# Order of the weight blocks, masks and token tiles at the start of a masked linear layer with a low-rank expert layer behind it

**Profile.** The page is one execution under the profiler, slowest core; times in us unless marked ns, Lnnn a source line. Parts: engine busy times, 40 slices in busy tenths (PEclk is TensorE's granted clock), DMA queues, the critical chain, the costliest instruction groups (busy, mean ns, idle before and its releaser), DMA issues.

```text
span 2116.7 us, 29074 instructions; the slowest of 8 cores (2085.3 to 2116.7 us)
## 1 busy us (share of the span) xinstructions
PE 1946.6 (92%) x11074; PEld 1026.0 (48%) x11074; DVE 779.7 (37%) x1551; ACT 524.5 (25%) x1433; POOL 84.2 (4%) x155
## 2 busy tenths in 40 slices
PE   0488889999999999968999998999999999999896
PEld 0377877444444444434474444444446444444342
DVE  5556444434044233767345654300005132100154
ACT  0012131111111133334324254221111111111144
POOL 2000000000010000000000000000000000000000
PEclk9799999999999999988999999999999999999998
DMA  9993939886388754798557898554424798749785
GB/s 133 171 173 59 168 62 155 146 149 124 54 153 145 167 152 150 185 229 205 160 113 195 213 232 211 117 102 82 84 58 125 194 237 226 191 86 204 189 282 210
DMA packets 90377, 332.94 MB, mean 157 GB/s; under 512 B 13824, under 2 KB 50688, under 8 KB 70016
## 3 DMA queue, kind: packets, MB, share of 16 engines
q0 software_dynamic: 25584, 167.45, 47.2%
q1 hardware_dynamic: 23184, 132.16, 17.9%
q10 hardware_dynamic: 41472, 31.48, 4.8%
HBM read 416.71 MB, written 81.79 MB: 236 GB/s over the span
## 4 chain that ended last, share of the span: by engine, by line
PE 75%; DMA 12%; DVE 7%; issue 3%; ACT 2%; ACTq 0%; DVEq 0%; POOL 0%; SPq 0%; POOLq 0%
PE ps L767 69%; DMA misc<-x 7%; PE ps L744 3%; DMA stga<-evs 2%; PE ps L779 2%; DMA ring<-bw 2%; DVE xT L1083 1%; DVE xT L1010 1%; DVE bst L1087 1%; ACT evs L870 1%; DVE misc L1079 1%; ACT ps L872 1%; DMA misc<-wtn 1%; PE ps L731 1%; ACT junk L803 0%
## 5 line engine op out<-in xcount | busy, mean ns | idle before, releaser
L767 PE MATMUL ps<-ring,xT 128*128 128x512 bf16 (+2 forms) x8576 | 1623.8, 350 | 59.1 <-DVE ring L947 31.1
L767 PEld LDWEIGHTS ps<-ring,xT 128*128 128x128 bf16 x8576 | 802.7, 99 | 850.5 <-issue 75.9
L870 ACT ACTIVATE evs<-ps 128x512 bf16<-128x512 f32 (+2 forms) x288 | 151.2, 525 | 1188.4 <-PE ps L767 573.4
L767 PE MATMUL ps<-misc,xT 128*128 128x257 bf16 (+1 forms) x1024 | 176.5, 333 | 10.8 <-DVE misc L989 10.6
L872 ACT ACTIVATE ps<-ps 128x512 f32<-128x512 f32 (+2 forms) x304 | 158.6, 522 | 0.0
L947 DVE TENSOR_SCALAR ring<-ring,bm 128x512 bf16<-128x512 bf16 (+1 forms) x264 | 74.4, 359 | 218.7 <-DMA ring<-wtw 217.7
L926 DVE TENSOR_REDUCE msum<-reg 128x2 f32<-128x2048 bf16 x48 | 109.1, 2284 | 104.0 <-DMA reg<-mk 104.0
L767 PEld LDWEIGHTS ps<-misc,xT 128*128 128x128 bf16 x1024 | 101.8, 100 | 81.1 <-issue 11.4
L1183 DVE TENSOR_SCALAR misc<-xT,sst 128x2048 f32<-128x2048 bf16 x16 | 20.5, 1283 | 265.8 <-DMA y<-misc 265.6
L1113 DVE COPY sst<-ps 128x28 f32<-128x28 f32 x16 | 3.0, 186 | 297.2 <-PE ps L744 297.2
L803 ACT ACTIVATE junk<-misc,sst 128x1024 bf16<-128x1024 f32 x64 | 73.5, 1149 | 147.8 <-DMA misc<-x 125.7
(11 more groups left out here) (104 smaller groups left out, 630.8 us busy)
## 6 DMA issues: line engine op xcount, KB each, us to landing
ring<-bw POOLq DMA_DIRECT2D x29, 2048.0 KB, 18.4
misc<-x SPq DMA_DIRECT2D x64, 512.0 KB, 8.7
ring<-wtw POOLq DMA_DIRECT2D x15, 2048.0 KB, 20.1
reg<-mk POOLq DMA_DIRECT2D x48, 512.0 KB, 7.3
y<-misc SPq DMA_DIRECT2D x24, 1024.0 KB, 11.7
xT<-xp POOLq DMA_DIRECT2D x16, 1024.0 KB, 60.1
xT<-stga SPq DMA_DIRECT2D x16, 1024.0 KB, 8.8
x1s<-xT SPq DMA_DIRECT2D x16, 1024.0 KB, 12.2
```

The lines of the kernel that those rows point to most:

```text
L767: ins = pe.matmul(b[:, 0:ow], lhsT(t, k), w[:, (k - k0) * sw:(k - k0) * sw + ow], start=(k == 0), stop=(k == KC - 1 and not low))
L870: sc.activation(out, p, AF.Copy, accum_out=acol[:, col:col + 1])
```

**Timings so far.**

| what | value |
|---|---|
| time, median of 3 runs (lowest, highest) | 2119.75 us (2115.17, 2452.86) |
| profiled execution: its time, its span | 2118.25 us, 2116.7 us |
| TensorE matmul busy | 1946.6 us, 92% of the span |
| VectorE, ScalarE busy | 779.7 us (37%), 524.5 us (25%) |
| DMA moved, mean over the span | 332.94 MB, 157 GB/s |
| ScalarE pass over 128x1024 with a sum | 1149 ns mean, 64 of them |
| VectorE sum of one mask piece (128x2048) | 2284 ns mean |

**Reference program.**

```python
# x: (16384, 4096) float32; LN: layer norm over the last axis, eps 1e-5
block = mask.reshape(128, 32, 128, 32).sum(axis=(1, 3)) > 0       # mask: (4096, 4096) int32
wm    = weight * repeat32x32(block)
x1    = x + LN(LN(x) @ wm.T)                                      # layer A
xf    = LN(x1)
logit = xf @ gate_W.T                                             # 28 experts, top 2, softmax
h     = einsum('nd,erd->ner', xf, lora_A) * gates * 2.0           # rank 8
y     = x1 + LN(xf @ base_W.T + einsum('ner,eor->no', h, lora_B)) # layer B
```

**Change tried.** There are four narrow blocks, all 256 wide. The masks of blocks 0 and 1 (pieces 0 to 7) and their weights are loaded ahead of all token tiles; the sixteen tiles then follow in a row, and after them come the masks and the weights of blocks 2 and 3. FIRST keeps to that order: blocks 0 and 1 over all tiles, then block 2, then block 3. ScalarE instead of VectorE sums mask pieces 4 to 11: 4 to 7 before its first eviction, 8 to 11 after evictions of the last tile of block 0 and the two that follow. Pieces from 8 on use two shared buffers instead of sixteen places in xT. The first block comes from the host with its two columns of ones, as two contiguous loads. In the transition between the layers, transposes, squares and maskings stand at other places in their engines' orders; evictions of layer A are numbered 16 fewer, since one narrow block is gone.

```diff
 BANKS = 8
-WIDTHS = [256, 256, 128, 128, 256]
-NARROW = len(WIDTHS)
...
-        a.append(Job(sum(WIDTHS[:j]), nw, j, [(n, 0, 32)], ALL))
+    for j in range(NARROW):
+        a.append(Job(j * NW, NW, j, [(n, 0, 32)], ALL))
...
-    last_misc = JA[9].pieces[0][0]
-    slot_of = [MISC_SLOT, 0, 1, 1, 2]
+    last_misc = JA[8].pieces[0][0]
+    slot_of = [MISC_SLOT, 0, 1, 2]
...
-FIRST = """k0 0.0 n0 1.0 n1 0.1 2.0 n2 1.1 3.0 n3 2.1 4.0 3.1 n4 5.0 4.1 n5 6.0 5.1 n6
-7.0 6.1 n7 8.0 7.1 n8 9.0 8.1 n9 9.1 0.2 1.2 2.2 10.0 3.2 n10 4.2 11.0 10.1 n11
-5.2 6.2 7.2 11.1 8.2 9.2 10.2 12.0 11.2 n12 0.3 13.0 12.1 n13 12.2 1.3 13.1 13.2
-2.3 3.3 4.3 5.3 6.3 7.3 8.3 9.3 10.3 11.3 14.0 12.3 n14 13.3 15.0 14.1 n15 14.2
-14.3 15.1 15.2 15.3 0.4 1.4 2.4 3.4 4.4 5.4 6.4 7.4 8.4 9.4 10.4 11.4 12.4 13.4
-14.4 15.4""".split()
-
-
-
-BEHIND = ({2: [0], 3: [1], 4: [2], 5: [3, 4], 6: [5], 7: [6, 7]},
+FIRST = """k0 0.0 n0 1.0 n1 2.0 3.0 n2 0.1 4.0 n3 1.1 5.0 n4 2.1 6.0 n5 3.1 7.0 n6 4.1 8.0
+n7 5.1 9.0 n8 6.1 10.0 n9 7.1 11.0 n10 8.1 12.0 n11 9.1 13.0 n12 10.1 14.0 n13
+11.1 15.0 n14 12.1 n15 13.1 14.1 15.1 0.2 1.2 2.2 3.2 4.2 5.2 6.2 7.2 8.2 9.2
+10.2 11.2 12.2 13.2 14.2 15.2 0.3 1.3 2.3 3.3 4.3 5.3 6.3 7.3 8.3 9.3 10.3 11.3
+12.3 13.3 14.3 15.3""".split()
+
+
+
...
 
-SQUARES = {136: [0, 1], 137: [2, 3], 138: [4], 139: [5], 141: [6], 142: [7],
-           143: [8], 144: [9], 145: [10], 146: [11], 147: [12], 148: [13], 153:
-           [14], 154: [15], 155: [16], 156: [17], 157: [18], 158: [19], 159:
-           [20], 160: [21], 164: [26, 27], 165: [30], 166: [31], 173: [32],
-           174: [33], 175: [34], 176: [35], 177: [36], 178: [37], 179: [38],
-           180: [39], 181: [40], 182: [41], 183: [42], 184: [43], 185: [44],
-           186: [45], 187: [46], 188: [47], 189: [48], 190: [49], 191: [50],
-           192: [51], 193: [52], 194: [53], 195: [54], 196: [55], 197: [56],
-           198: [57], 199: [58], 200: [59], 201: [60], 202: [61], 203: [62],
-           204: [63]}
-SQUARES_TH = {1: [22, 23, 24, 25], 2: [28, 29]}
+SQUARES = {121: [0, 1], 122: [2, 3], 123: [4], 124: [5], 125: [6, 7], 126: [8],
+           127: [9], 128: [10, 11, 12, 13], 131: [14, 15], 132: [16, 17], 133:
+           [18, 19], 135: [20], 136: [21], 137: [22], 138: [23], 139: [24],
+           140: [25], 141: [26, 27], 142: [28], 143: [29], 157: [32], 158:
+           [33], 159: [34], 160: [35], 161: [36], 162: [37], 163: [38], 164:
+           [39], 165: [40], 166: [41], 167: [42], 168: [43], 169: [44], 170:
+           [45], 171: [46], 172: [47], 173: [48], 174: [49], 175: [50], 176:
+           [51], 177: [52], 178: [53], 179: [54], 180: [55], 181: [56], 182:
+           [57], 183: [58], 184: [59], 185: [60], 186: [61], 187: [62], 188:
+           [63]}
+SQUARES_TH = {2: [30, 31]}
 
...
     def mpiece(q):
-        if q < 16:
+        if q < 8:
...
+    def wait_mask(eng, q):
+
+        if 4 <= q < 12:
+            eng.wait_ge(c_ma, 2 * (q - 3))
+        else:
+            eng.wait_ge(c_mr, q + 1 if q < 4 else q - 7)
+
...
-                    if q in (16, 17):
+                    if q in (8, 9):
                         g.wait_ge(c_wm, 1)
-                    if q >= 18:
-                        g.wait_ge(c_mr, q - 1)
...
-                                ).then_inc(s_me[q] if q < 16 else s_m[q % 2], 16)
+                                ).then_inc(s_me[q] if q < 8 else s_m[q % 2], 16)
 
             def token_rows(t):
-                if t >= 8:
...
 
             def first_half(h):
-                first = wslot(0).rearrange("p (k n) -> p k n", k=KC, n=C0W)
-                g.dma_start(first[:, 16 * h:16 * h + 16, 0:NW],
-                            wtn[:, 16 * h * NW:(16 * h + 16) * NW].rearrange(
-                                "p (k n) -> p k n", k=16, n=NW)
-                            ).then_inc(s_n[0] if h else s_wa, 16)
+                z = slice(16 * h * C0W, 16 * (h + 1) * C0W)
+                g.dma_start(wslot(0)[:, z], wt0[:, z]).then_inc(s_n[0] if h else s_wa, 16)
 
             mask_of(0, 4)
             first_half(0)
             first_half(1)
-            token_rows(0)
-            token_rows(1)
             mask_of(4, 4)
             columns(1)
-            for t in range(2, 10):
+            for t in range(NT):
                 token_rows(t)
-            mask_of(8, 2)
+            mask_of(8, 4)
             columns(2)
-            token_rows(10)
-            token_rows(11)
-            mask_of(10, 2)
+            mask_of(12, 4)
             columns(3)
-            token_rows(12)
-            token_rows(13)
-            mask_of(12, 4)
-            columns(4)
-            token_rows(14)
-            token_rows(15)
             mask_of(16, 8)
+            a_piece(JA[4], 0)
+            a_piece(JA[4], 1)
+            mask_of(24, 8)
             a_piece(JA[5], 0)
-            a_piece(JA[5], 1)
-            mask_of(24, 8)
-            a_piece(JA[6], 0)
             made = 32
-            for j in range(6, len(JA)):
+            for j in range(5, len(JA)):
                 if made < NPIECE:
                     mask_of(made, 8)
                     made += 8
...
+            def mask_sums(q):
+
+                if q < 8:
+                    sc.wait_ge(s_me[q], 16)
+                else:
+                    sc.wait_ge(s_m[q % 2], 16 * (q // 2 - 3))
+                for b in range(2):
+                    n = 2 * (q - 4) + b
+                    if n:
+                        sc.wait_ge(c_ma, n)
+                    sc.activation(junk[:], mpiece(q)[:, 1024 * b:1024 * (b + 1)],
+                                  AF.Copy, accum_out=msum[:, 2 * q + b:2 * q + b + 1]
+                                  ).then_inc(c_ma, 1)
+
             def squares(n):
...
 
             tg = 0
             d = 0
+            for q in range(4, 8):
+                mask_sums(q)
+            after = {CNT.mm_of["a", 0, 15]: [8, 9],
...
+                        for q in after.get(m, []):
...
                 for q in range(q0, q0 + n):
-                    if q < 16:
+                    if q < 8:
                         v.wait_ge(s_me[q], 16)
                     else:
-                        v.wait_ge(s_m[q % 2], 16 * (q // 2 - 7))
+                        v.wait_ge(s_m[q % 2], 16 * (q // 2 - 3))
                     v.tensor_reduce(msum[:, 2 * q:2 * q + 2],
                                     mpiece(q).rearrange("p (b z) -> p b z",
                                                         b=2, z=1024),
                                     AX.X, ALU.add).then_inc(c_mr, 1)
-                v.wait_ge(c_mr, q0 + n)
+                mask_set(q0, n)
+
+            def mask_set(q0, n):
+
+                wait_mask(v, q0 + n - 1)
                 vf(v.tensor_scalar(bm[:, 2 * q0:2 * (q0 + n)],
                                    msum[:, 2 * q0:2 * (q0 + n)], 0.0, None,
...
-            vf(v.memset(first[:, :, NW:C0W], 1.0))
             mask_of(0, 4)
             column_sums(0)
             column_sums(1)
             column_means()
             first_columns()
-            centred(0)
-            mask_of(4, 1)
-            centred(1)
...
-            mask_of(5, 3)
+            mask_set(4, 4)
             masked(JA[1], 0)
-            for t in range(2, 9):
+            for t in range(NT):
                 centred(t)
-            mask_of(8, 1)
-            centred(9)
-            mask_of(9, 1)
+            mask_set(8, 4)
             masked(JA[2], 0)
-            centred(10)
-            mask_of(10, 1)
-            centred(11)
-            mask_of(11, 1)
+            mask_of(12, 4)
             masked(JA[3], 0)
-            centred(12)
-            mask_of(12, 1)
-            centred(13)
-            mask_of(13, 3)
-            masked(JA[4], 0)
-            centred(14)
-            centred(15)
             v.wait_ge(c_xs, NT)
             v.tensor_scalar(S("nm0", 0, NT), S("xs", 0, NT), -1.0 / D, None,
                             ALU.mult).then_inc(c_nm, 1)
             mask_of(16, 8)
+            masked(JA[4], 0)
+            masked(JA[4], 1)
+            mask_of(24, 8)
             masked(JA[5], 0)
-            masked(JA[5], 1)
-            mask_of(24, 8)
-            masked(JA[6], 0)
             mask_of(32, 8)
             made = 40
-            for j in range(6, 11):
+            for j in range(5, 10):
                 masked(JA[j], 1)
                 masked(JA[j + 1], 0)
                 if made < NPIECE:
...
             between(1)
             rows(0)
-            masked(JA[11], 1)
             between(2)
             rows(1)
-            masked(JA[12], 0)
             between(3)
             rows(2)
+            masked(JA[10], 1)
             between(4)
             rows(3)
-            masked(JA[12], 1)
-            masked(JA[13], 0)
+            masked(JA[11], 0)
             between(5)
             rows(4)
+            masked(JA[11], 1)
             between(6)
             rows(5)
-            masked(JA[13], 1)
+            masked(JA[12], 0)
             between(7)
```

(77 more changed lines are left out.)

**Forecast.** TensorE was taken to bound the kernel from about 300 us on, with the change acting before that. Narrow blocks ending 357 - 316 = 41 us earlier, the transition counted as 0, led to a predicted 2082 us, range 2060 to 2112.

**Effect.** New time over old: 0.9959, so close to no change.

The changed kernel takes 2109.31 us (median of 6 runs, 2107.03 to 2111.70). Against the kernel before on the same chip the ratio is 0.9959, 95% interval 0.9947 to 0.9970: about 9 us faster, where 38 us were forecast. The profiled execution took 2111.7 us with a span of 2110.2 us.

What follows compares the result with a forecast made beforehand.

Steps and rivals of the forecast that it cites:

- Narrow blocks of the kernel before end at 357 us: Start of the kernel before: narrow blocks end at about 357 us, from some 64 narrow matmuls, 7 us, in 350:400.
- First load 6 us earlier, first tile at about 60 us: Start: block 0's load, ended at 38.2 us before, comes 6 us earlier as contiguous rows; first tile at about 60 us.
- TensorE waits for DMA only over the first four tiles and has done both blocks at about 190 us: Blocks 0 and 1: tiles come every 6.1 us, each costing 2 x 3.65 us and a mean step; done at about 190 us.
- the end forecast at 316: End of the narrow blocks in the changed kernel: blocks 2 and 3 end at 316 us, against 357 before.
- Wait of 8 to 12 us for masks 8 to 11 and block 2's weights: Before block 2: masks wait for ScalarE, weights queue behind them, ready at about 202 us; new wait of 8 to 12 us.
- Two 256-wide blocks in 114 us: Blocks 2 and 3 on TensorE: 2 x 57 us, while block 3 and the first wide block are loaded.
- Some 8 us saved in work: Narrow blocks: two 128-wide matmuls cost 0.127 us against 0.11 for one 256-wide, so some 8 us saved.
- The transition between the layers counts 0: Transition between the layers: earlier squares and transposes counted as 0, between 12 us saved and 25 lost.
- The danger named there: Transition: ScalarE waits for x quarters, evictions stop, TensorE loses 40 us; with early clock loss 2130 us; no separate chance given.
- The sum gives 41 us: Start, up to the end of the narrow blocks: 357 - 316 = 41 us earlier, all on the path.

**Why the prediction was too high.**

**The main cause.** The change gained 9 us (0.4%) because its best stretch, sixteen token tiles in a row, is also the one in which stores land slowest. Each narrow block is evicted into one of four places and stored to DRAM as 64 KB in rows of 512 bytes. While tiles filled the DMA engines a store took 25 us in the median; ScalarE then evicted one block per 6.4 us or so where TensorE makes one per 3.65, and its evictions waited 54.5 us for stores between 60 and 210 us (22.2 us in the kernel before). A kernel that stores no narrow block, and the same bytes later with wide ones (so that 1,024 columns of layer A's output are left without their own values), is otherwise the changed kernel: its TensorE worked from 100 to 165 us without a pause, its narrow blocks ended at 319 us instead of 344, and the ratio to the kernel before went from 0.9959 to 0.9818. Up to the end of the narrow blocks TensorE was idle there for 85.0 us instead of 98.4; the other 12 of the 25 us are slower work behind the idle times (mean granted clock from 100 to 200 us: 0.974 there, 0.893 with the stores in place; means of the cores).

**Why more places helped only in part.** With eight half-size eviction places in place of four the kernel took 2090.6 us (ratio 0.9862), and its narrow blocks ended at 328 us, 16 us earlier. The DMA view of the changed kernel from 100 to 166 us (packets, MB, share of the engines; then KB of one store and the median us to landing):

```profile
q0 software_dynamic: 1553, 10.35, 96.3%
q10 hardware_dynamic: 1644, 0.75, 5.6%
...
stga<-evs ACTq DMA_DIRECT2D x10, 64.0 KB, 25.0
```

The token queue and the store queue moved nearly the same number of packets, but one of 6.7 KB and the other of 456 bytes in the mean. That is what taking turns packet by packet would give, and it sizes the wait: 64 KB are some 144 packets, 9 on each of 16 engines; an engine moved 1553 / 16 = 97 token packets in 66 us, one per 0.68 us; 9 turns take 6.1 us, near the 6.4 us per eviction. From 100 to 160 us, while the tiles last, the counts are one for one with four places and, in the second view, with eight; so they are in all eight cores of either kernel, to within 4 packets:

```profile
q0 software_dynamic: 1327, 9.51, 96.9%
q10 hardware_dynamic: 1329, 0.60, 5.1%
```

```profile
q0 software_dynamic: 1332, 9.49, 96.6%
q10 hardware_dynamic: 1335, 0.61, 5.1%
```

More stores in flight do not change that rate, so eight places gave a longer buffer (16 us of the 25) and no faster stores. What counts is the number of the load queue's packets, not their bytes. Beside token tiles (7.2 KB in the mean) the store queue passes 22 packets in a microsecond. In the kernel before, from 124 to 130 us, the load queue brings mask pieces (3.8 KB), and the store queue passes 39; in the kernel with eight places and block 2's weights loaded earlier, from 170 to 176 us, these weights come in packets of 16 KB, and the store queue passes 10. It is one for one each time:

```profile
q0 software_dynamic: 237, 0.89, 92.7%
q10 hardware_dynamic: 235, 0.11, 9.0%
```

```profile
q0 software_dynamic: 61, 1.00, 101.0%
q10 hardware_dynamic: 61, 0.03, 2.6%
```

The Trainium skill states such turns ("DMA: Bandwidth & Descriptors", section "Queues, rings and completion order": an engine goes round the queue rows that have work and drains a whole packet, typically 9 to 17 descriptors, from one row before it switches). The counts agree with turns, but with turns of one of the profile's packets: in the three stretches of 2 us from 170 to 176 us the two queues pass 21 and 21, 19 and 19, 21 and 21, little more than one on each engine, where turns of nine would show as bursts.

**The steps of the prediction.**

- Narrow blocks of the kernel before end at 357 us: right (357.0 in that core).
- First load 6 us earlier, first tile at about 60 us: nearly. The load ended 6.1 us earlier, TensorE started at 63.8 us.
- "TensorE waits for DMA only over the first four tiles and has done both blocks at about 190 us": this is the step that failed. The sum counted the loads of that stretch and the matmuls, but no store and no eviction, so it put the wait for stores at nothing; with the stores moved away that wait proved to be 25 us. The last tile of block 0 was done at 199 us, where the sum implies about 175 (190 less four steps of 3.65), and both blocks at 216. The chain of waits of the kernel before already had stores in it (start, length, what):

```profile
131.00 19.64 DMA stga<-evs
...
216.16 16.02 DMA stga<-evs
...
250.10 16.00 DMA stga<-evs
```

Its end at 357 us holds their cost, 16 us by the kernel before with its narrow stores moved away; the end forecast for the changed kernel was worked out without any. With the stores moved away the changed kernel did nearly what the sum said: 174.3 us for the tile, 319 for the end forecast at 316.
- Wait of 8 to 12 us for masks 8 to 11 and block 2's weights: 14.9 us in the slowest core, mechanism right. Loading the weights earlier did not win it back, since that load, in packets of 16 KB, slowed the stores ahead of it: idle time moved from after 200 us (15.3 to 5.6 us) to before it (15.9 to 22.8 us), and the time was 2105 us, not clearly less.
- Two 256-wide blocks in 114 us: 112 us, right.
- Some 8 us saved in work by 256-wide matmuls in place of pairs of 128-wide ones: they show only without the stores. Up to the end of the narrow blocks TensorE was busy for about 242 us in the kernel before and 234 in the changed one when the narrow stores were moved away, but for 247 and 246 with the stores in place, where the slower work behind the idle times took it back.
- The transition between the layers counts 0: nearly. With the old transition put back the kernel took 2105.5 us against 2109.3, so the new one costs 4 us by the times, 8 by the ratios. The danger named there, some 40 us lost to evictions that stop behind ScalarE's squares, did not come: TensorE's idle time between 750 and 1060 us fell from 22.2 to 18.0 us.
- The sum gives 41 us and the forecast takes 38 of them, without a reason.

Of the 41 us forecast at the end of the narrow blocks, 11.7 came; 25 of the 29 missing are the stores. The rest was not separated; with the stores moved away block 2 still started 3 us later than forecast, behind a wait of 14.4 us. Without narrow stores in either kernel the change still gains about 20 us there and 16 us in time. That 2109 us lies inside the stated range of 2060 to 2112 does not speak for the working, which had no store in it.

**What to carry to other kernels.**

Before packing loads into one unbroken row, look at who else needs the DMA engines in that stretch: a store whose landing frees a buffer can be on TensorE's path, however few bytes it has. Price it from the packet counts of both queues, as turns, and not from its bytes. More buffers put the wait off. By this pricing fewer and larger packets of the store, or smaller packets beside it, or another time for it would help; of these only the other time was tried. And when the cost of the new order is built from parts, build the old one from the same parts too: a wait left out of one side alone appears as a gain.

**What the hardware showed that was not expected.**

A store of 64 KB landed in 1.6 us at the quickest in the changed kernel's first 210 us and in up to 26.1 us beside the token queue; with eight places up to 42.4 us, and up to 51.0 us when block 2's weights were also loaded earlier. Beside loads in packets of 16, 7.2 and 3.8 KB the stores passed 10, 22 and 39 packets in a microsecond, one for each packet of the loads. In the changed kernel the store queue took 5.6% of the engines' time from 100 to 166 us and still set TensorE's pace: 412 matmuls in 65 us, where 600 were done with these stores moved away.
